# Attention and feed-forward kernel: the first norm's block moves ahead of the probabilities', half of which ScalarE issues

## Chip, cores and metric

One core of a Trainium2 chip. The metric is the device time of the whole program in microseconds (us), the median of several executions; lower is better.

## The reference, cut to what matters

For 32 batches with x and ctx of 512 x 512 float32:

```
k, v   = ctx @ Wk.T + bk, ctx @ Wv.T + bv
q      = layernorm(x) @ Wq.T + bq
x1     = x + softmax(q @ k.T) @ v
result = x1 + layernorm(x1) @ (W + up_aux @ lora_up @ lora_down @ down_aux).T + b
```

## The kernel before

A 512 x 512 matrix lies in SBUF as four tiles of 128 rows (j) or of 128 contracted columns (c). Each float32 product is three products of a rounded "hi" part and a "lo" rest, `product` (L871): hi x hi, hi x lo, lo x hi for each of four c, so 12 matmuls of 128x512 for a tile of output and 48 for a matrix. TensorE does five such matrices for a batch b, 240 matmuls, in this order: `g(0..3)` (xn times the merged weight Wq.T Wk, into gT), `v(0)`, `scores(0..3)`, `v(1..3)`, `ffn(0..3)` of batch b-1, `output(0..3)` (probabilities times v). g and v share the two PSUM banks bank_gv, ffn and output the two banks bank_af. So g(2) waits for `lo_of_g(0)`, g(3) for `lo_of_g(1)`, v(0) for `lo_of_g(2)` and v(1) for `lo_of_g(3)`; ffn(2) waits for `y_of(b-1, 0)`, output(0) for `y_of(b-1, 2)` and then, chunk by chunk, for `lo_of_p` and `lo_of_v`; g(0) takes its chunks as `lo_of_xn` delivers them (L946).

Three matrices must be transposed on the way: xn (the first norm, of batch b+1), p (the probabilities of b) and x1's norm (the second norm, of b-1). VectorE transposes 32x32 blocks (`turn_xn`, `turn_p`, `turn_x1`, one instruction for each j), and 16 DMAs of 64 KB (`move_blocks`, L243, issued at L250) bring the blocks to their place. Then ScalarE rounds the landed matrix to hi (`hi_of_xn` L416, `hi_of_p` L403, `hi_of_x1` L412), and GpSimd (xn, x1: L538, L543) or VectorE (p: L620) writes the lo over it. xn and x1 go through the one buffer x_blocks, p through p_blocks.

The layer norms: for x, `stats_of_x` and `dot_of_x` on VectorE for each tile j (`stats_and_dot`; the dot is x times a weight row, for the constant of the scores), then GpSimd's `rstd_of_x` once for all four tiles and `q_dot_bk_of`, then ScalarE's `norm_of_x` (L329) for each tile, which waits for that one offset. For x1, `x1_and_its_stats` (L712, VectorE) follows each output tile, then `rstd_of_x1` (GpSimd, one tile), `norm_of_x1` (ScalarE, L374), `turn_x1` (VectorE). GpSimd also adds the biases (`add_bv`, `add_b`) and makes lo of ctx (L533).

Everything is ordered by hand: each engine has one instruction stream, written out in its `step`, and waits on semaphores in that order. A step is one batch; `every_batch` (L220) does batch 0 alone, then a loop on the chip of ten turns of three batches, then batch 31. The step of b prepares x of b+1 and finishes x1 of b-1. All DMAs are issued by SyncE, in the order: x of b+1, moves of x1, ctx of b+1, moves of p, moves of xn, output of b-1.

The lines the prediction speaks of: VectorE's order around g in the step from L728: `turn_x1(b-1, 2)`, `lo_of_g(0)`, `turn_x1(b-1, 3)`, `stats_and_dot(0)`, `lo_of_g(1)`, `stats_and_dot(1)`, `lo_of_g(2)`, ...; at its end `lo_of_v(3)`, four `inverse_sum`, `y_of` 0 and 1, `lo_of_p` 0 to 3, `y_of` 2 and 3, then `x1_and_its_stats`. ScalarE (L377): `norm_of_x1` 2 and 3 between `hi_of_g` 0 and 1, `hi_of_g` 2 and 3, then `norm_of_x` 0 and 1, `hi_of_v(0)`, `probabilities`.

Of the kernel before, what the change touches and what calls it, by code (L numbers as in the profile page):

```python
# [17 lines left out]
def xattn_ffn_kernel(nc, x, ctxT, wq, wk, wkT, wvT, wT, bq, bk_column, bk, bv, b_ffn,  # L18
# [11 lines left out]
    with ExitStack() as stack:  # L30
# [28 lines left out]

        p_blocks = sb("p_blocks", [P, NQ, NT, NT, Q])  # L60
        x_blocks = sb("x_blocks", [P, NQ, NT, NT, Q])

# [9 lines left out]
        bq_rows, bk_rows = b_rows[:, :], bv_rows[:, :]  # L72
        wkT_raw = p_blocks[:, :, :, :, :].rearrange("p d c j r -> p d (c j r)")
        spare = x_blocks[:, :, :, :, :].rearrange("p d c j r -> p d (c j r)")
        up_sb, t1_sb, t2_sb = spare[0:UDIM, 0, :], spare[0:RANK, 1, :], spare[0:UDIM, 2, :]
# [144 lines left out]
        def every_batch(engine, step):  # L220
# [5 lines left out]
            step(B // 3, 1, last=True)  # L226

        block = stack.enter_context(nc.Block())

        @block.sync  # L230
        def _(sp):
# [11 lines left out]
            def move_blocks(blocks, whole, landed):  # L243


                for a in range(NQ):
                    for d in range(NQ):
                        to = full(whole[d * Q:(d + 1) * Q, :, :]).rearrange(
                            "p c (j a r) -> p (c j) a r", j=NT, a=NQ)[:, :, a, :]
                        sp.dma_start(to, blocks[a * Q:(a + 1) * Q, d, :, :, :].rearrange("p c j r -> p (c j) r")  # L250
                                     ).then_inc(landed, DMA)

# [25 lines left out]
            def step(third, slot, first=False, last=False):  # L278
                b = third * 3 + slot
                if not last:  # L280
                    if first:
                        sp.wait_ge(wf_lo_set, NT)
                    else:

                        sp.wait_ge(y_out, (b - 1) * NT * DMA + DMA)
                        sp.wait_ge(wv_lo_set, NT)
                    for j in range(NT):
                        load_x(b + 1, (slot + 1) % 3, j)
                if not first:
                    sp.wait_ge(x1_turned, count(b - 1, NT - 1))  # L290
                    move_blocks(x_blocks, x1T_lo, x1T_in)
                if not last:
                    sp.wait_ge(ctx_lo_set, count(b, NT - 1))
                    load_ctx(b + 1)
                if not first:
                    sp.wait_ge(p_turned, count(b - 1, NT - 1))
                    move_blocks(p_blocks, pT_lo, pT_in)
                if not last:
                    sp.wait_ge(g_done, count(b, NT - 1))
                    sp.wait_ge(xn_turned, count(b, NT - 1))  # L300
                    move_blocks(x_blocks, xnT_lo, xnT_in)
# [12 lines left out]
        def _(act):  # L314
# [3 lines left out]
            def norm_of_x(b, slot, j, first=False):  # L318

                if first:  # L320
                    act.wait_ge(offset_set, 1)
                    to = row[:, j, :]
                else:
                    act.wait_ge(offset_set, b + 1)
                    act.wait_ge(dot_set, count(b, NT - 1))
                    if j >= 2:
                        act.wait_ge(xn_turned, count(b - 1, j - 2))
                    to = row[:, 2 + j % 2, :]
                act.activation(to, x_sb[:, slot, j, :], ACT.Identity, bias=offset[:, j:j + 1],  # L329
                               scale=rstd[:, j:j + 1]).then_inc(xn_set, 1)  # L330
# [46 lines left out]
            def step(third, slot, first=False, last=False):  # L377
# [75 lines left out]
                probabilities(3)  # L453
                if not first and not last:
                    norm_of_x(b + 1, next_slot, 2)
                hi_of_v(1)
                if first:
                    first_hi_of_p(1)
                    norm_of_x(b + 1, next_slot, 0)
                    norm_of_x(b + 1, next_slot, 1)  # L460
                elif not last:
                    norm_of_x(b + 1, next_slot, 3)
# [35 lines left out]
        def _(pool):  # L498
# [76 lines left out]
            def step(third, slot, first=False, last=False):  # L575
                b = third * 3 + slot
                next_slot, past_slot = (slot + 1) % 3, (slot + 2) % 3
                if first:
# [3 lines left out]
                    q_dot_bk_of(b, slot)  # L582
                    pool.wait_ge(bias_in, 2 * DMA)
                else:
                    for j in range(NT):
                        add_b(b - 1, past_slot, j)
                if not last:
                    rstd_of_x(b + 1)
                    q_dot_bk_of(b + 1, next_slot)
                for j in range(NT):  # L590
                    add_bv(b, slot, j)
                if not first:
                    for c in range(NT):
                        lo_of_x1(b - 1, c)
                if not last:
                    for c in range(NT):
                        lo_of_ctx(b + 1, c)
                    lo_of_xn(b + 1, 0)
                rstd_of_x1(b, 0)
                if not last:  # L600
                    lo_of_xn(b + 1, 1)
                rstd_of_x1(b, 1)
                if not last:
                    lo_of_xn(b + 1, 2)
                    lo_of_xn(b + 1, 3)
                rstd_of_x1(b, 2)
                rstd_of_x1(b, 3)

# [5 lines left out]
        def _(dve):  # L614
# [22 lines left out]
            def dot_of_x(b, slot, j):  # L637
                if j:
                    dve.wait_ge(dot_set, count(b, j - 1))
                elif not (isinstance(b, int) and b == 0):  # L640
                    dve.wait_ge(dot_set, count(b - 1, NT - 1))
                dve.tensor_tensor_reduce(row[:, 2 + j % 2, :], x_sb[:, slot, j, :], u_rows[:, :], 1.0, 0.0,
# [6 lines left out]
            def turn_p(b, j):  # L649
                dve.wait_ge(p_set, count(b, j))  # L650
                turn(p_blocks, j, row[:, j % 2, :], p_turned)

            def turn_xn(b, j):
                dve.wait_ge(xn_set, count(b, j))
                turn(x_blocks, j, row[:, 2 + j % 2, :], xn_turned)

            def turn_x1(b, j):
                dve.wait_ge(xn1_set, count(b, j))
                if j == 0:

                    dve.wait_ge(xnT_in, (b + 1) * MOVES)
                turn(x_blocks, j, row[:, j % 2, :], x1_turned)

# [64 lines left out]
            def step(third, slot, first=False, last=False):  # L728
# [30 lines left out]

                def stats_and_dot(j):  # L760
                    if not last:
                        stats_of_x(b + 1, next_slot, j)
                        dot_of_x(b + 1, next_slot, j)

                def turn_next(j):
                    if not last:
                        if j == 0 and not first:

                            dve.wait_ge(x1T_in, b * MOVES)
                        if j == 0 and first:  # L770
# [16 lines left out]
                if not first:  # L787
                    stats_and_dot(1)
                else:
# [5 lines left out]
                if not first:  # L795
                    stats_and_dot(2)
                lo_of_g(3)
                if not first:
                    stats_and_dot(3)
                else:  # L800
                    wf_sums()
                lo_of_v(0)
                if first:
                    split_of_wf()
                maximum(0)
# [15 lines left out]
                if first:  # L821
                    first_lo_of_p(1)
                    for j in range(NT):
                        stats_and_dot(j)
                    turn_next(0)
                    turn_next(1)
                else:
                    turn_next(2)
                lo_of_v(2)
# [262 lines left out]
```

## Time and profile before

| | us |
|---|---|
| median of 3 runs (1919.59 to 1921.64) | 1920.61 |
| the profiled execution, its own time | 1916.23 |
| its span | 1914.3 |
| TensorE busy | 1822.0 |
| VectorE, GpSimd, ScalarE busy | 1184.7, 978.9, 745.4 |
| mean TensorE clock granted, share of full | 0.986 |

The span is the time from the first to the last instruction of the profiled execution; 1.9 us lie around it. Matmuls overlap, so their count times their own duration is more than the busy time: what a matmul costs in a row of them is the distance of two starts.

### The profile page before, as it was taken

The page shows a single profiled execution, that of the slowest core. Times are in us where ns is not written, and L with a number is a line of the kernel's source. Part 1 is how long each engine was busy: PE and PEld are TensorE (multiplying, and loading weights), DVE is VectorE, ACT ScalarE, POOL GpSimd, SP SyncE. Part 2 cuts the span into 40 slices and gives each one's busy share as a digit, 9 for nine tenths or more (in the row PEclk, how much of TensorE's full clock was granted, in tenths as well). Part 3 has the DMA queues.
Part 4 walks back from the last instruction along what each step waited for, and adds up shares of the span by engine and source line. Part 5 has one row for each costly group of instructions (what it writes and reads, how often), then busy time and mean ns, then how long its engine had stood idle before and what let it go on. Part 6 is the DMA issues. An engine that isn't in the chain of part 4 may idle for free.

```text
span 1914.3 us, 26081 instructions
## 1 busy us (share of the span) xinstructions
PE 1822.0 (95%) x7820; PEld 1468.7 (77%) x7820; DVE 1184.7 (62%) x2713; ACT 745.4 (39%) x1313; POOL 978.9 (51%) x1094
## 2 busy tenths in 40 slices
PE   7899999999999999999999999999999999999998
PEld 5677778777788777788777787777787777787787
DVE  5666555666656666556666655665656666556654
ACT  5344343443343433343433443433434433434431
POOL 3365454555454555454654554654545554545551
PEclk8989999999999999999999999999999999999999
DMA  5234544444444445444445454445444445444432
GB/s 182 64 90 114 123 99 108 100 113 117 107 113 110 94 113 123 101 119 89 113 108 130 98 122 82 113 114 110 112 107 101 110 118 110 110 110 99 113 74 66
DMA packets 843235, 205.53 MB, mean 107 GB/s; under 512 B 790794, under 2 KB 790794, under 8 KB 843168
## 3 DMA queue, kind: packets, MB, share of 16 engines
q1 hardware_dynamic: 843168, 204.90, 45.5%
q14 instruction: 57, 0.47, 0.1%
q8 instruction: 10, 0.16, 0.0%
HBM read 73.71 MB, written 33.55 MB: 56 GB/s over the span
## 4 chain that ended last, share of the span: by engine, by line
PE 42%; issue 26%; DVE 15%; POOL 12%; ACT 3%; SPq 1%; DMA 0%; DVEq 0%; POOLq 0%; ACTq 0%
PE bank_af L876 5%; PE bank_af L878 5%; PE bank_af L877 5%; PE bank_gv L876 5%; PE bank_gv L877 5%; PE bank_gv L878 5%; POOL ctx_lo L533 4%; PE bank_s L878 4%; PE bank_s L876 4%; PE bank_s L877 4%; POOL x1T_lo L543 3%; DVE stats L719 2%; DVE x_sb L716 2%; DVE stats L628 2%; DVE gT_lo L734 2%
## 5 line engine op out<-in xcount | busy, mean ns | idle before, releaser
L538 POOL TENSOR_TENSOR xnT_lo<-xnT_lo,xnT_hi 128x512 fp32r<-128x512 f32 x124 | 158.5, 1289 | 367.1 <-ACT xnT_hi L416 367.1
L876 PE MATMUL bank_gv<-xnT_hi,m_hi 128*128 128x512 f32 x512 | 216.1, 422 | 69.7 <-DVE gT_lo L734 41.3
L533 POOL TENSOR_TENSOR ctx_lo<-ctx_raw,ctx_hi 128x512 fp32r<-128x512 f32 x128 | 163.0, 1308 | 231.7 <-ACT ctx_hi L316 231.7
L646 DVE STREAM_TRANSPOSE x_blocks<-row 128x512 f32<-128x512 f32 x248 | 172.8, 697 | 129.2 <-ACT row L374 100.8
L620 DVE TENSOR_TENSOR v_lo<-bank_gv,v_hi 128x512 fp32r<-128x512 f32 x128 | 88.4, 691 | 218.5 <-ACT v_hi L388 218.5
L876 PE MATMUL bank_af<-v_hi,pT_hi 128*128 128x512 f32 x512 | 200.9, 392 | 8.0 <-DVE v_lo L620 5.4
L877 PE MATMUL bank_gv<-xnT_lo,m_hi 128*128 128x512 f32 x512 | 205.7, 402 | 0.0
L878 PE MATMUL bank_gv<-xnT_hi,m_lo 128*128 128x512 f32 x512 | 205.3, 401 | 0.0
L876 PE MATMUL bank_af<-wf_hi,x1T_hi 128*128 128x512 f32 x512 | 200.0, 391 | 1.9 <-DVE x1T_lo L620 1.9
L877 PE MATMUL bank_af<-v_lo,pT_hi 128*128 128x512 f32 x512 | 200.0, 391 | 0.0
L878 PE MATMUL bank_af<-v_hi,pT_lo 128*128 128x512 f32 x512 | 200.0, 391 | 0.0
L878 PE MATMUL bank_af<-wf_hi,x1T_lo 128*128 128x512 f32 x512 | 199.7, 390 | 0.0
L877 PE MATMUL bank_af<-wf_lo,x1T_hi 128*128 128x512 f32 x512 | 199.7, 390 | 0.0
L876 PE MATMUL bank_gv<-wv_hi,ctx_hi 128*128 128x512 f32 x512 | 199.6, 390 | 0.0
L876 PE MATMUL bank_s<-ctx_hi,gT_hi 128*128 128x512 f32 x512 | 199.3, 389 | 0.0
L878 PE MATMUL bank_gv<-wv_hi,ctx_lo 128*128 128x512 f32 x512 | 199.2, 389 | 0.0
L877 PE MATMUL bank_gv<-wv_lo,ctx_hi 128*128 128x512 f32 x512 | 199.2, 389 | 0.0
L878 PE MATMUL bank_s<-ctx_hi,gT_lo 128*128 128x512 f32 x512 | 199.2, 389 | 0.0
L877 PE MATMUL bank_s<-ctx_lo,gT_hi 128*128 128x512 f32 x512 | 199.2, 389 | 0.0
L876 PEld LDWEIGHTS bank_gv<-xnT_hi,m_hi 128*128 128x128 f32 x512 | 99.2, 194 | 129.3 <-DVE gT_lo L734 54.8
L416 ACT ACTIVATE xnT_hi<-xnT_lo 128x512 fp32r<-128x512 f32 x124 | 68.1, 620 | 268.8 <-DMA xnT_lo<-x_blocks 268.8
L563 POOL TENSOR_TENSOR x_sb<-x_sb,b_rows 128x512 f32<-128x512 f32 x128 | 169.8, 1359 | 2.3 <-issue 2.3
(118 smaller groups left out, 3653.9 us busy)
## 6 DMA issues: line engine op xcount, KB each, us to landing
x_sb<-in_x SPq DMA_DIRECT2D x128, 256.0 KB, 3.2
ctx_raw<-in_ctxT SPq DMA_DIRECT2D x32, 1024.0 KB, 5.4
out<-x_sb SPq DMA_DIRECT2D x128, 256.0 KB, 2.2
xnT_lo<-x_blocks SPq DMA_DIRECT2D x496, 64.0 KB, 2.1
x1T_lo<-x_blocks SPq DMA_DIRECT2D x496, 64.0 KB, 2.1
pT_lo<-p_blocks SPq DMA_DIRECT2D x496, 64.0 KB, 2.1
x_sb<-in_wq SPq DMA_DIRECT2D x4, 256.0 KB, 5.1
x_sb<-in_wk SPq DMA_DIRECT2D x4, 256.0 KB, 5.5
```

The costliest lines, as they stand in the source:

```text
L416: act.activation(xnT_hi[:, c, :], full(xnT_lo[:, c, :]), ACT.Identity).then_inc(xnT_hi_set, 1)
L533: pool.tensor_tensor(ctx_lo[:, c, :], ctx_raw[:, c, :], full(ctx_hi[:, c, :]), ALU.subtract).then_inc(ctx_lo_set, 1)
L538: pool.tensor_tensor(xnT_lo[:, c, :], full(xnT_lo[:, c, :]), full(xnT_hi[:, c, :]), ALU.subtract).then_inc(xnT_lo_set, 1)
L543: pool.tensor_tensor(x1T_lo[:, c, :], full(x1T_lo[:, c, :]), full(x1T_hi[:, c, :]), ALU.subtract).then_inc(x1T_lo_set, 1)
L563: pool.tensor_tensor(x_sb[:, slot, j, :], x_sb[:, slot, j, :], b_rows[:, :], ALU.add).then_inc(x1b_set, 1)
L620: dve.tensor_tensor(lo, whole, full(hi), ALU.subtract).then_inc(done, 1)
L628: dve.bn_stats(stats[:, j, :], x_sb[:, slot, j, :]).then_inc(stats_set, 1)
L646: dve.transpose(blocks[:, :, :, j, :], source.rearrange("p (c d r) -> p d c r", d=NQ, r=Q)).then_inc(done, 1)
L716: dve.scalar_tensor_tensor(x_sb[:, slot, j, :], bank_af[j % 2][:, :], inv_sum[:, j:j + 1], x_sb[:, slot, j, :], ALU.mult, ALU.add).then_in ...
L876: pe.matmul(bank_[:, :], l_hi, r_hi, start=(c == 0), stop=False)
L877: pe.matmul(bank_[:, :], l_hi, r_lo, start=False, stop=False)
L878: last = pe.matmul(bank_[:, :], l_lo, r_hi, start=False, stop=(c == NT - 1))
```

## The change

The buffers change partners: p and x1's norm share rows_blocks, xn has xn_blocks alone. `move_blocks` takes the issuing engine and a range of quadrants. SyncE's order becomes x, ctx, moves of x1, moves of xn, the first half of the moves of p, output; ScalarE issues the other half of p's moves after `hi_of_v(2)`. `stats_and_dot` is split; the stats of the next batch stand two by two ahead of `lo_of_g(1)` and `lo_of_g(2)`, the turns of xn between and behind the last lows of g, the dots among the lows of v. ScalarE norms x between `hi_of_g` 1 and `hi_of_v(0)` and makes hi of xn right after `hi_of_v(3)`. GpSimd makes lo of xn before `q_dot_bk_of` and before lo of ctx, and the four `rstd_of_x1` stand alone at its end. The first batch keeps an order like the old one.

The diff, cut to its core:

```diff
-        p_blocks = sb("p_blocks", [P, NQ, NT, NT, Q])
-        x_blocks = sb("x_blocks", [P, NQ, NT, NT, Q])
+        rows_blocks = sb("rows_blocks", [P, NQ, NT, NT, Q])
+        xn_blocks = sb("xn_blocks", [P, NQ, NT, NT, Q])
...
+        def move_blocks(engine, blocks, whole, landed, quadrants=range(NQ)):
+            for a in quadrants:
+                for d in range(NQ):
...
@@ SyncE, step
                 if not first:
-                    sp.wait_ge(x1_turned, count(b - 1, NT - 1))
-                    move_blocks(x_blocks, x1T_lo, x1T_in)
-                if not last:
                     sp.wait_ge(ctx_lo_set, count(b, NT - 1))
                     load_ctx(b + 1)
                 if not first:
-                    sp.wait_ge(p_turned, count(b - 1, NT - 1))
-                    move_blocks(p_blocks, pT_lo, pT_in)
+                    sp.wait_ge(x1_turned, count(b - 1, NT - 1))
+                    move_blocks(sp, rows_blocks, x1T_lo, x1T_in)
                 if not last:
                     sp.wait_ge(g_done, count(b, NT - 1))
                     sp.wait_ge(xn_turned, count(b, NT - 1))
-                    move_blocks(x_blocks, xnT_lo, xnT_in)
+                    move_blocks(sp, xn_blocks, xnT_lo, xnT_in)
+                if not first:
+                    sp.wait_ge(p_turned, count(b - 1, NT - 1))
+                    move_blocks(sp, rows_blocks, pT_lo, pT_in, range(0, NQ // 2))
@@ ScalarE, norm_of_x and step
-                    act.wait_ge(dot_set, count(b, NT - 1))
+                    act.wait_ge(dot_set, count(b - 1, NT - 1))
...
+                elif not last:
+                    norm_of_x(b + 1, next_slot, 0)
                 hi_of_g(2)
+                if not first and not last:
+                    norm_of_x(b + 1, next_slot, 1)
+                    norm_of_x(b + 1, next_slot, 2)
                 hi_of_g(3)
...
                 elif not last:
-                    norm_of_x(b + 1, next_slot, 0)
-                    norm_of_x(b + 1, next_slot, 1)
+                    norm_of_x(b + 1, next_slot, 3)
                 hi_of_v(0)
...
                 hi_of_v(2)
...
+                else:
+                    act.wait_ge(p_turned, count(b - 1, NT - 1))
+                    move_blocks(act, rows_blocks, pT_lo, pT_in, range(NQ // 2, NQ))
                 hi_of_v(3)
+                if not first and not last:
+                    for c in range(NT):
+                        hi_of_xn(c)
...
                 if not first:
                     for c in range(NT):
                         hi_of_p(c)
-                if not last:
+                if first:
                     for c in range(NT):
                         hi_of_xn(c)
@@ GpSimd, step, batches 1 to 30
                     for j in range(NT):
                         add_b(b - 1, past_slot, j)
+                    if not last:
+                        rstd_of_x(b + 1)
+                    for j in range(NT):
+                        add_bv(b, slot, j)
+                    for c in range(NT):
+                        lo_of_x1(b - 1, c)
+                    if not last:
+                        for c in range(NT):
+                            lo_of_xn(b + 1, c)
                 if not last:
-                    rstd_of_x(b + 1)
                     q_dot_bk_of(b + 1, next_slot)
+                    for c in range(NT):
+                        lo_of_ctx(b + 1, c)
...
                 for j in range(NT):
-                    add_bv(b, slot, j)
...
-                    lo_of_xn(b + 1, 0)
-                rstd_of_x1(b, 0)
-                if not last:
-                    lo_of_xn(b + 1, 1)
-                rstd_of_x1(b, 1)
...
+                    rstd_of_x1(b, j)
@@ VectorE, turns and step
             def turn_p(b, j):
                 dve.wait_ge(p_set, count(b, j))
+                if j == 0:
+                    dve.wait_ge(x1T_in, b * MOVES)
...
             def turn_x1(b, j):
                 dve.wait_ge(xn1_set, count(b, j))
-                if j == 0:
-                    dve.wait_ge(xnT_in, (b + 1) * MOVES)
+                if j == 0 and not (isinstance(b, int) and b == 0):
+                    dve.wait_ge(pT_in, b * MOVES)
...
+                def stats_of_next(j):
                     if not last:
+                        if j == 0:
+                            dve.wait_ge(q_dot_set, b + 1)
                         stats_of_x(b + 1, next_slot, j)
+                def dot_of_next(j):
+                    if not last:
                         dot_of_x(b + 1, next_slot, j)
...
                     turn_x1(b - 1, 3)
-                    stats_and_dot(0)
+                    stats_of_next(0)
+                    stats_of_next(1)
...
                 lo_of_g(1)
-                    stats_and_dot(1)
+                    stats_of_next(2)
+                    stats_of_next(3)
...
                 lo_of_g(2)
-                    stats_and_dot(2)
+                    turn_next(0)
                 lo_of_g(3)
-                    stats_and_dot(3)
+                    turn_next(1)
...
                 lo_of_v(0)
+                    turn_next(2)
+                    turn_next(3)
...
                     turn_p(b, 0)
-                    turn_next(0)
                 maximum(2)
                     turn_p(b, 1)
-                    turn_next(1)
...
                 lo_of_v(1)
-                    turn_next(2)
+                    dot_of_next(0)
                 lo_of_v(2)
-                    turn_next(3)
+                    dot_of_next(1)
+                    dot_of_next(2)
                 lo_of_v(3)
+                    dot_of_next(3)
```

## Rows read from the trace of the kernel before

**Rows 1.** The page, busy time of each engine.
```profile
PE 1822.0 (95%) x7820; PEld 1468.7 (77%) x7820; DVE 1184.7 (62%) x2713; ACT 745.4 (39%) x1313; POOL 978.9 (51%) x1094
```

**Rows 2.** TensorE waits: whom for, us in total, times, longest.
```profile
PE bank_gv L876 <- DVE gT_lo L734: 41.3, 29, 2.4
PE bank_gv L876 <- POOL xnT_lo L538: 26.6, 63, 5.1
```

**Rows 3.** Timeline of TensorE: start us, us, engine, line; idle before.
```profile
99.08 0.79 PE L876 MATMUL bank_gv<-xnT_hi,m_hi 128*128 128x512 f32 x1 [5.10 <-POOL xnT_lo L538]
...
913.55 0.39 PE L876 MATMUL bank_gv<-xnT_hi,m_hi 128*128 128x512 f32 x1
...
924.20 0.50 PE L876 MATMUL bank_gv<-xnT_hi,m_hi 128*128 128x512 f32 x1 [1.07 <-DVE gT_lo L734]
...
927.05 0.39 PE L876 MATMUL bank_gv<-wv_hi,ctx_hi 128*128 128x512 f32 x1
...
979.62 0.50 PE L876 MATMUL bank_gv<-xnT_hi,m_hi 128*128 128x512 f32 x1 [2.16 <-DVE gT_lo L734]
...
1837.74 0.39 PE L876 MATMUL bank_gv<-xnT_hi,m_hi 128*128 128x512 f32 x1
```

**Rows 4.** Windows of TensorE: us, busy (matmuls), granted clock, DMA share, GB/s.
```profile
924.30:928.00 3.70, 3.70 (x17) 1.00 0.59 102
979.70:984.50 4.80, 4.80 (x14) 0.64 0.38 66
99.10:107.00 7.90, 7.16 (x15) 0.51 0.17 59
```

**Rows 5.** Timeline of VectorE, the same batch, and the start of a loop turn.
```profile
905.64 0.75 DVE L716 SCALAR_TENSOR_TENSOR x_sb<-bank_af,inv_sum,x_sb 128x512 f32<-128x512 f32 x1 [2.09 <-PE bank_af L878]
...
916.32 0.71 DVE L716 SCALAR_TENSOR_TENSOR x_sb<-bank_af,inv_sum,x_sb 128x512 f32<-128x512 f32 x1
...
920.14 0.71 DVE L646 STREAM_TRANSPOSE x_blocks<-row 128x512 f32<-128x512 f32 x1 [0.39 <-ACT row L374]
920.77 0.65 DVE L628 BATCH_NORM_STATS2 stats<-x_sb 128x6 f32<-128x512 f32 x1
...
921.94 1.53 DVE L642 CUSTOM_DVE_ANT_0 row<-x_sb,u_rows 128x512 f32<-128x512 f32 x1
...
923.41 0.74 DVE L734 SCALAR_TENSOR_TENSOR gT_lo<-bank_gv,g_bias,gT_hi 128x512 fp32r<-128x512 f32 x1
...
930.14 0.68 DVE L642 CUSTOM_DVE_ANT_0 row<-x_sb,u_rows 128x512 f32<-128x512 f32 x1
...
978.22 0.71 DVE L646 STREAM_TRANSPOSE x_blocks<-row 128x512 f32<-128x512 f32 x1 [2.80 <-issue]
```

**Rows 6.** Timeline of ScalarE.
```profile
919.29 0.82 ACT L374 ACTIVATE row<-x_sb,offset,rstd 128x512 f32<-128x512 f32 x1 [0.35 <-POOL offset L552]
...
927.25 0.69 ACT L383 ACTIVATE gT_hi<-bank_gv,g_bias 128x512 fp32r<-128x512 f32 x1 [3.39 <-PE bank_gv L878]
932.11 1.52 ACT L329 ACTIVATE row<-x_sb,offset,rstd 128x512 f32<-128x512 f32 x2 [4.17 <-POOL offset L517]
...
955.65 2.20 ACT L403 ACTIVATE pT_hi<-pT_lo 128x512 fp32r<-128x512 f32 x4 [3.96 <-DMA pT_lo<-p_blocks]
```

**Rows 7.** Timeline of GpSimd; its first row is of the setup.
```profile
12.15 3.40 POOL L508 TENSOR_TENSOR v_lo<-x_sb,v_hi 128x512 fp32r<-128x512 f32 x2
...
931.94 0.20 POOL L521 TENSOR_TENSOR q_mean<-minus_mean,sum_u 128x4 f32<-128x4 f32 x1
...
950.21 5.05 POOL L533 TENSOR_TENSOR ctx_lo<-ctx_raw,ctx_hi 128x512 fp32r<-128x512 f32 x4 [7.09 <-ACT ctx_hi L316]
```

**Rows 8.** Timeline of SyncE's DMA queue.
```profile
943.44 10.70 SPq L250 DMA_DIRECT2D pT_lo<-p_blocks  x16
```

**Rows 9.** VectorE: a low of the setup, the four lows of the probabilities.
```profile
14.33 1.77 DVE L620 TENSOR_TENSOR v_lo<-x_sb,v_hi 128x512 fp32r<-128x512 f32 x1
...
956.32 2.50 DVE L620 TENSOR_TENSOR pT_lo<-pT_lo,pT_hi 128x512 fp32r<-128x512 f32 x4 [1.17 <-ACT pT_hi L403]
```

More of the change, by code:

```diff
@@ L72, in xattn_ffn_kernel @@
         bq_rows, bk_rows = b_rows[:, :], bv_rows[:, :]
-        wkT_raw = p_blocks[:, :, :, :, :].rearrange("p d c j r -> p d (c j r)")
-        spare = x_blocks[:, :, :, :, :].rearrange("p d c j r -> p d (c j r)")
+        wkT_raw = rows_blocks[:, :, :, :, :].rearrange("p d c j r -> p d (c j r)")
+        spare = xn_blocks[:, :, :, :, :].rearrange("p d c j r -> p d (c j r)")
         up_sb, t1_sb, t2_sb = spare[0:UDIM, 0, :], spare[0:RANK, 1, :], spare[0:UDIM, 2, :]
@@ L226, in every_batch @@
             step(B // 3, 1, last=True)
+        def move_blocks(engine, blocks, whole, landed, quadrants=range(NQ)):
+            for a in quadrants:
+                for d in range(NQ):
+                    to = full(whole[d * Q:(d + 1) * Q, :, :]).rearrange(
+                        "p c (j a r) -> p (c j) a r", j=NT, a=NQ)[:, :, a, :]
+                    engine.dma_start(to, blocks[a * Q:(a + 1) * Q, d, :, :, :].rearrange("p c j r -> p (c j) r")
+                                     ).then_inc(landed, DMA)
         block = stack.enter_context(nc.Block())
@@ L241, in load_ctx @@
                              ).then_inc(ctx_in, DMA)
[L243 to L251, printed above, removed]
             load_x(0, 0, 0)
@@ L288, in step @@
                         load_x(b + 1, (slot + 1) % 3, j)
-                if not first:
-                    sp.wait_ge(x1_turned, count(b - 1, NT - 1))
-                    move_blocks(x_blocks, x1T_lo, x1T_in)
-                if not last:
                     sp.wait_ge(ctx_lo_set, count(b, NT - 1))
@@ L453, in step @@
                 probabilities(3)
-                if not first and not last:
-                    norm_of_x(b + 1, next_slot, 2)
                 hi_of_v(1)
@@ L460, in step @@
                     norm_of_x(b + 1, next_slot, 1)
-                elif not last:
-                    norm_of_x(b + 1, next_slot, 3)
                 hi_of_v(2)
@@ L586, in step @@
                         add_b(b - 1, past_slot, j)
-                if not last:
-                    rstd_of_x(b + 1)
-                    q_dot_bk_of(b + 1, next_slot)
-                for j in range(NT):
-                    add_bv(b, slot, j)
-                if not first:
+                    if not last:
+                        rstd_of_x(b + 1)
+                    for j in range(NT):
+                        add_bv(b, slot, j)
                     for c in range(NT):
                         lo_of_x1(b - 1, c)
+                    if not last:
+                        for c in range(NT):
+                            lo_of_xn(b + 1, c)
                 if not last:
+                    q_dot_bk_of(b + 1, next_slot)
                     for c in range(NT):
                         lo_of_ctx(b + 1, c)
-                    lo_of_xn(b + 1, 0)
-                rstd_of_x1(b, 0)
-                if not last:
-                    lo_of_xn(b + 1, 1)
-                rstd_of_x1(b, 1)
[L603 to L607, printed above, removed]
+                if first:
+                    for c in range(NT):
+                        lo_of_xn(b + 1, c)
+                for j in range(NT):
+                    rstd_of_x1(b, j)
             every_batch(pool, step)
@@ L640, in dot_of_x @@
                 elif not (isinstance(b, int) and b == 0):
-                    dve.wait_ge(dot_set, count(b - 1, NT - 1))
+                    dve.wait_ge(xn_turned, count(b - 1, NT - 1))
                 dve.tensor_tensor_reduce(row[:, 2 + j % 2, :], x_sb[:, slot, j, :], u_rows[:, :], 1.0, 0.0,
@@ L650, in turn_p @@
                 dve.wait_ge(p_set, count(b, j))
-                turn(p_blocks, j, row[:, j % 2, :], p_turned)
+                if j == 0:
+                    dve.wait_ge(x1T_in, b * MOVES)
+                turn(rows_blocks, j, row[:, j % 2, :], p_turned)
             def turn_xn(b, j):
                 dve.wait_ge(xn_set, count(b, j))
-                turn(x_blocks, j, row[:, 2 + j % 2, :], xn_turned)
+                turn(xn_blocks, j, row[:, 2 + j % 2, :], xn_turned)
             def turn_x1(b, j):
                 dve.wait_ge(xn1_set, count(b, j))
-                if j == 0:
-                    dve.wait_ge(xnT_in, (b + 1) * MOVES)
-                turn(x_blocks, j, row[:, j % 2, :], x1_turned)
+                if j == 0 and not (isinstance(b, int) and b == 0):
+                    dve.wait_ge(pT_in, b * MOVES)
+                turn(rows_blocks, j, row[:, j % 2, :], x1_turned)
             def y_of(b, slot, j):
@@ L758, in first_lo_of_p @@
                     lo_of(pT_lo[:, :, tile(j)], spread(bank_s[j]), pT_hi[:, :, tile(j)], pT_lo_set)
-                def stats_and_dot(j):
+                def stats_of_next(j):
                     if not last:
+                        if j == 0:
+                            dve.wait_ge(q_dot_set, b + 1)
                         stats_of_x(b + 1, next_slot, j)
+                def dot_of_next(j):
+                    if not last:
                         dot_of_x(b + 1, next_slot, j)
@@ L767, in turn_next @@
                         if j == 0 and not first:
-                            dve.wait_ge(x1T_in, b * MOVES)
+                            dve.wait_ge(xnT_in, b * MOVES)
                         if j == 0 and first:
@@ L804, in step @@
                     split_of_wf()
+                else:
+                    turn_next(2)
+                    turn_next(3)
                 maximum(0)
@@ L823, in step @@
                     for j in range(NT):
-                        stats_and_dot(j)
+                        stats_of_next(j)
                     turn_next(0)
@@ L838, in step @@
                     turn_next(3)
+                    for j in range(NT):
+                        dot_of_next(j)
+                else:
+                    dot_of_next(3)
                 for j in range(NT):
```

## The prediction

> **What bounds the kernel now.** I read the page first: TensorE is busy 1822.0 of 1914.3 us [rows 1], so it sets the time, and only what it waits for can be won or lost: the other engines are to be seen as busy for a half to two thirds of the span. Its waits name two causes in the steady part: lo of gT, 41.3 us, and lo of xn, 26.6 us [rows 2]. Then I laid the timelines of the five engines over one batch beside each other, and windows for the clock. G is the start of its g(0), 913.55 [rows 3]; times without a name are us after G. V is the start of v(0).
>
> A pure product of 12 matmuls takes 2.72 us: from the restart of g(3) at 924.20 to v(0) at 927.05 it is 2.85 with a restart's 0.11 and rounding [rows 3]. So g should take 10.88 and the batch 20 x 2.72 = 54.40. V stands at 13.50 instead: 2.6 us of waits in g. The 30 periods from 99.08 to 1837.74 [rows 3] last 57.96 each, 3.56 over the floor. In the first batch of a loop turn VectorE stands still 2.80 us with no releaser [rows 5], TensorE waits 2.16 us for gT_lo at 979.62 [rows 3], and behind that the granted clock is 0.64 over 4.8 us [rows 4]: 14 matmuls take 4.8 us where 14 x 0.2267 = 3.2 would do, with V some 1.8 us later by the clock alone. After the usual idle of 1.07 us it stayed at full [rows 3, 4].
>
> **What the change removes.** Lo of xn is made before the next g(0), so the xn wait goes (about 1.2 per batch). GpSimd no longer puts a 1.25 us lo of xn between the second norm's scales, so the x1 chain is faster. Follow it. x1 of tile 0 starts at 905.64, G - 7.91 [rows 5]; the tiles follow each 2.72, the last at G + 0.25. From there to ScalarE's norm is 2.97 (916.32 to 919.29) [rows 5, 6], to the turn 0.85 more (920.14). Tile 3's norm is ready at 3.2, stands behind hi_of_g(0) (2.72 + 0.20, for hi follows the product by 0.20: 927.25 against 927.05 [rows 3, 6]; some 0.6 long) and starts at 3.5; its turn at 4.35, not 6.6 as now. A turn takes 0.63, a tile's stats 1.17 [rows 5]. Two stats end at 7.3; lo_of_g(1) then, and lo to TensorE is 0.79 (923.41 to 924.20): g(3) may start at 8.1, its turn is 8.16. The gT_lo wait of g(3) goes as well. The slow dot of 1.53 leaves this place.
>
> **What it adds, first place: v(0).** norm_of_x(0) now stands ahead of hi_of_g(2), and it needs the one offset of all four tiles, so stats 2 and 3, which VectorE does after lo_of_g(1). Queued behind it on ScalarE is the hi that lets v(0) into its bank. lo_of_g(1) 7.3 to 8.0, two stats to 10.3; from the end of the last stats to ScalarE's norm is 1.97 (930.14 to 932.11) [rows 5, 6]: norm at 12.3, 0.71 long, hi_of_g(2) 13.0, lo 0.7 later (955.65 to 956.32 [rows 6, 9]), TensorE at 14.5. v(0) could start at 10.88: a wait of 3.6 us, in every one of the 30 batches. Then the clock. Idle of 2.16 led to 1.8 lost; idle of 5.10 to a granted 0.51 over 7.9 us, some 3.5 lost [rows 4]. Mine is nearest to the first but above it, so 1.8, with 0 and 3.5 as ends; I put it ahead of V, so that what follows counts from V at full clock.
>
> **Second place: ffn(2).** ScalarE issues eight DMAs after hi_of_v(2), at V + 19.7 (seven products, 19.0, the 0.20 and a hi of some 0.5; p is turned by V + 16.4, where SyncE's moves start now, 943.44 [rows 3, 8]). No ScalarE issue is in the trace; SyncE's 16 take 10.70, 0.67 each [rows 8]. I take 0.67, with 0 as one end and twice that as the other. So hi_of_v(3) starts at V + 25.1 instead of 22.0, lo_of_v(3) at 25.7, dot(3), the four inverse sums (0.35), y_of(0). The dot meets GpSimd's lo of xn, which ScalarE now feeds from V + 25.6: a dot beside GpSimd's large add took 1.53, alone 0.68 [rows 5]. y_of(0) starts at V + 28.2, ffn(2) at 29.0; it was free to start at 27.2: 1.8.
>
> **Third place: output(0).** ScalarE does four hi of xn, of ctx and of p one after the other, 2.20 for four [rows 6]: hi of p at V + 29.8 (now 28.6). GpSimd makes lo of xn from 26.3 to 31.7, four small ones (0.20 each, some 1.0 with gaps), and lo of ctx, 5.05 for four, to 37.8 [rows 7]. Now it is idle while VectorE makes lo of p (ctx is finished at 955.3), and four take 2.50 [rows 9]. Beside GpSimd's two-input work a low of VectorE took 1.77 (14.33, against GpSimd's 12.15 to 15.55) [rows 7, 9]. With one of the four in GpSimd's gap: 1.6, 0.6, 1.6, 1.6 from 30.5, to 35.9; y_of(2) after them, output(0) at 36.7. After ffn(2)'s wait TensorE would come at 34.4: 2.3 more. The two waits make 4.1 beyond 32.64, where output(0) stands now; a clock drop in the first is swallowed by the second. The ends: with free issues the first is gone and y_of(2) comes at 32.5, 0.65 left; with 1.34 per issue while both queues run, 2 more. The Trainium skill (SBUF - State Buffer, Who interferes with whom) says that a VectorE instruction with two SBUF inputs contends with a GpSimd one that reads SBUF, and that the second to issue blocks fully. By it a low could wait for a whole GpSimd instruction (5.05 / 4) and take 1.9 at worst, which would make three lows 0.9 longer than my sum; the trace's 1.53 and 1.77 agree with it.
>
> **What costs nothing, and its cover.** SyncE's moves: x1 from 5 to 15.7 after G (landed 17.2, the first turn of p waits for them at 24: cover 7); xn from the last turn, some 21.4, to 32.1, then half of p from V + 16.4 to 21.7, all landed before ScalarE takes them. The moves of p now end at V + 27.1 and hid as well, so that half of them leaves SyncE wins nothing on TensorE. The wait of turn_x1(0) for p's landing (V + 26.6) is met 13 us ahead. q_dot of b+1 is done 30 us before the scores' shift wants it, lo of ctx 15 us before the next v(0). The output is written from V + 37 and x of b+2 lands about when the next g begins, 5 us before its stats.
>
> **The sum.** A usual batch: 14.5 + 1.8 + 36.7 + 10.9 = 63.9. The first of a turn: VectorE's 2.80 makes turn 2 end at 5.6; lo_of_g(0) lets g(2) start 0.95 late, lo_of_g(1) g(3) another 0.95, all later ones 1.9: 65.8. Mean (2 x 63.9 + 65.8) / 3 = 64.5, against 57.96: 6.5 x 30 = 196. Batch 0 loses four dots (2.7) ahead of the turns of xn, whose lateness shows as 5.10 at 99.08 [rows 3]: 3 back. So +193: the profiled execution's own 1916.2 (span 1914.3) would be 2109; on the median of 1920.6, 4 above it, 2114 us.
>
> **Rivals.** (A) ScalarE's issues cost it next to nothing. Nothing in the trace prices them; only SyncE's speak against. Then 54.4 + 3.6 + 1.8 + 0.65 and 0.65 of a turn's start: 61.1, +94 - 3: 2012. With the clock at full as well, 59.3: 1958. (B) Both queues' issues take turns, 1.34 each while SyncE is still at its half: +2 per batch, 2174. For it: the two stretches overlap by 2 us and more. The Trainium skill (Perfetto Trace Analysis, DMA Instruction - HWDGE) says that an issue holds a shared descriptor generator, its span beginning with a wait for the lock; no run here shows it yet. (C) The other side: v(0)'s wait is small, and the waits in g are a net win. The place is ScalarE's norm_of_x(0). Even with free issues and no clock loss, the batch is 54.4 plus that wait plus 1.3, and 57.96 is reached at a wait of 2.3: the point from which it decides is the offset at ScalarE by 11.0, not 12.3. If it were there at 10.0, the wait would be 1.3 and the mean batch 57.0: -29, 1892. Against it: every step of the chain is a row, and the code fixes their order. For it: the three conditions are each possible, and 1.3 us is not much over a chain of ten steps. (D) No net effect: A, a full clock, and that wait at 2.3: 1921.
>
> **How the numbers follow.** The forecast 0.58, A 0.22, B 0.11, C 0.06, D 0.03. A change under 0.2% can't be told from none here. The forecast, A and B are all slower: 0.91 in sum; C gives faster, 0.06; D the same, 0.03. The range takes A (but its full-clock corner) and B with the clock's upper end cut: 1975 to 2190.
>
> **What would show it.** Right: v(0) waits some 3.6 us for gT_lo in each batch, with ScalarE idle for the offset (L329's row) between hi_of_g 1 and 2; a low clock behind it; no xnT_lo wait; ffn(2) and output(0) wait for y_of; lows of p of 1.5 and more. ScalarE's eight issues in a row of 0.67. Wrong: TensorE busy as before with v(0) on time, issues of 0.1, or lows of p still at 0.62.

## The result

The changed kernel took 2045.24 us in the median (2043.08 to 2048.26), 1.0654 times the time before (95% interval 1.0635 to 1.0672): slower by 125 us where 193 were forecast, inside the range of 1975 to 2190. In the later comparisons the kernel before had medians of 1917.0 to 1917.6.

The page of the changed kernel, TensorE's busy time and the DMA queues (q10 is ScalarE's), which answer to [rows 1]:

```profile
PE 1860.1 (91%) x7820; PEld 1493.2 (73%) x7820; DVE 1242.5 (61%) x2713; ACT 740.9 (36%) x1313; POOL 1022.6 (50%) x1094
...
q1 hardware_dynamic: 712224, 188.63, 38.6%
q10 hardware_dynamic: 130944, 16.27, 4.8%
```

What TensorE waited for, to be read against [rows 2]:

```profile
PE bank_gv L900 <- DVE gT_lo L744: 112.7, 49, 3.3
PE bank_af L900 <- DVE x_sb L677: 43.9, 30, 2.6
```

The wait for xn's lo is gone but for one of 4.2 us ahead of batch 1; the wait for gT's lo has grown from 41.3 to 112.7 us, and a wait for y_of (x_sb, on bank_af) of 43.9 is new. The timelines of one batch show where. Its g(0) starts at 973.4. TensorE:

```profile
987.66 0.77 PE L900 MATMUL bank_gv<-wv_hi,ctx_hi 128*128 128x512 f32 x1 [3.16 <-DVE gT_lo L744]
...
1018.10 0.50 PE L900 MATMUL bank_af<-wf_hi,x1T_hi 128*128 128x512 f32 x1 [1.45 <-DVE x_sb L677]
...
1023.72 0.50 PE L900 MATMUL bank_af<-v_hi,pT_hi 128*128 128x512 f32 x1
```

ScalarE and its DMA queue (ACTq), which answer to [rows 6]:

```profile
985.34 0.81 ACT L329 ACTIVATE row<-x_sb,offset,rstd 128x512 f32<-128x512 f32 x1 [5.64 <-POOL offset L523]
986.06 0.67 ACT L383 ACTIVATE gT_hi<-bank_gv,g_bias 128x512 fp32r<-128x512 f32 x1
...
1008.53 5.57 ACTq L236 DMA_DIRECT2D pT_lo<-rows_blocks  x8
...
1014.15 0.60 ACT L388 ACTIVATE v_hi<-bank_gv 128x512 fp32r<-128x512 f32 x1 [5.03 <-issue]
```

VectorE, against [rows 5, 9]:

```profile
980.69 0.74 DVE L744 SCALAR_TENSOR_TENSOR gT_lo<-bank_gv,g_bias,gT_hi 128x512 fp32r<-128x512 f32 x1
...
986.76 0.75 DVE L744 SCALAR_TENSOR_TENSOR gT_lo<-bank_gv,g_bias,gT_hi 128x512 fp32r<-128x512 f32 x1 [2.98 <-ACT gT_hi L383]
...
1015.39 1.80 DVE L649 CUSTOM_DVE_ANT_0 row<-x_sb,u_rows 128x512 f32<-128x512 f32 x1
...
1017.38 1.26 DVE L677 TENSOR_TENSOR x_sb<-bank_af,x_sb 128x512 f32<-128x512 f32 x2
...
1019.46 3.60 DVE L626 TENSOR_TENSOR pT_lo<-pT_lo,pT_hi 128x512 fp32r<-128x512 f32 x4 [0.82 <-ACT pT_hi L403]
```

The second of these four lows by itself:

```profile
1020.07 1.78 DVE L626 TENSOR_TENSOR pT_lo<-pT_lo,pT_hi 128x512 fp32r<-128x512 f32 x1
```

GpSimd, against [rows 7]:

```profile
1015.35 5.96 POOL L544 TENSOR_TENSOR xnT_lo<-xnT_lo,xnT_hi 128x512 fp32r<-128x512 f32 x4 [10.03 <-ACT xnT_hi L416]
1021.27 0.64 POOL L527 TENSOR_TENSOR q_mean<-minus_mean,sum_u 128x4 f32<-128x4 f32 x1
1021.99 0.53 POOL L530 TENSOR_TENSOR q_centred<-q_mean,dot_u 128x4 f32<-128x4 f32 x1
1022.60 0.52 POOL L532 TENSOR_TENSOR q_scaled<-q_centred,rstd 128x4 f32<-128x4 f32 x1
1023.20 0.20 POOL L534 TENSOR_TENSOR q_dot_bk<-q_scaled,bqbk 128x4 f32<-128x4 f32 x1
1023.35 5.05 POOL L539 TENSOR_TENSOR ctx_lo<-ctx_raw,ctx_hi 128x512 fp32r<-128x512 f32 x4
```

The last of those four lows of xn by itself:

```profile
1019.54 1.76 POOL L544 TENSOR_TENSOR xnT_lo<-xnT_lo,xnT_hi 128x512 fp32r<-128x512 f32 x1
```

And two windows of TensorE, behind the wait for v(0) and behind the wait for ffn(2), against [rows 4]:

```profile
987.50:991.10 3.60, 3.44 (x9) 0.53 0.43 75
1018.10:1024.00 5.90, 5.90 (x25) 1.00 0.24 89
```

The reader is to see this. ScalarE sat 5.64 us until the first norm's offset came, while g(2) had long been finished; hi_of_g(2) is its next instruction (986.06), its lo is 0.70 later, v(0) another 0.90. TensorE was idle 3.16 us, and the next eight matmuls ran at half clock: their starts are 0.43 apart instead of 0.23 (the window with a ninth shows 0.53). On the other side of the batch ScalarE had nothing but DMA issues for 5.57 us, hi_of_v(3) came late, the dot met lo of xn on GpSimd (1.80 instead of 0.68), and TensorE was idle 1.45 before ffn(2). Output(0) (1023.72) has no wait of note: the lows of p took 3.60 for four, not 5.4.

The usual batch lasts 61.4 us from g(0) to g(0), the mean of the 30 is 62.37 (97.27 to 1968.37), against 57.96 before: 132 us. At both ends together 5 us came back, which leaves the 127 by which the profiled span grew (1914.3 to 2041.3).

### The profile page after: what moved, and what is told of

Same layout as the page of the kernel before. It is cut to its first block, busy times and chain, and to the rows that moved or that the text cites. A ratio compares the mean times of both kernels' runs of the same rounds, so it can differ in the third digit from the quotient of the medians.

```text
span 2041.3 us, 26122 instructions
## 1 busy us (share of the span) xinstructions
PE 1860.1 (91%) x7820; PEld 1493.2 (73%) x7820; DVE 1242.5 (61%) x2713; ACT 740.9 (36%) x1313; POOL 1022.6 (50%) x1094
## 4 chain that ended last, share of the span: by engine, by line
PE 62%; DVE 16%; issue 7%; ACTq 7%; ACT 4%; POOL 2%; SPq 1%; DVEq 0%; DMA 0%; POOLq 0%
PE bank_af L900 9%; PE bank_af L901 8%; PE bank_af L902 8%; ACTq L236 7%; PE bank_gv L900 6%; PE bank_s L900 6%; PE bank_gv L902 6%; PE bank_s L901 6%; PE bank_gv L901 6%; PE bank_s L902 6%; DVE stats L634 4%; DVE row L649 3%; DVE gT_lo L744 2%; ACT v_hi L388 2%; POOL rstd L520 2%
## 5 line engine op out<-in xcount | busy, mean ns | idle before, releaser
L544 POOL TENSOR_TENSOR xnT_lo<-xnT_lo,xnT_hi 128x512 fp32r<-128x512 f32 x124 | 183.7, 1511 | 305.2 <-ACT xnT_hi L416 305.2
L549 POOL TENSOR_TENSOR x1T_lo<-x1T_lo,x1T_hi 128x512 fp32r<-128x512 f32 x124 | 157.7, 1295 | 311.8 <-ACT x1T_hi L412 311.8
L900 PE MATMUL bank_gv<-wv_hi,ctx_hi 128*128 128x512 f32 x512 | 217.7, 425 | 94.5 <-DVE gT_lo L744 94.5
L374 ACT ACTIVATE row<-x_sb,offset,rstd 128x512 f32<-128x512 f32 x128 | 104.1, 814 | 401.7 <-POOL offset L558 401.7
L900 PE MATMUL bank_af<-wf_hi,x1T_hi 128*128 128x512 f32 x512 | 204.0, 398 | 45.8 <-DVE x_sb L677 43.9
L900 PE MATMUL bank_gv<-xnT_hi,m_hi 128*128 128x512 f32 x512 | 204.8, 400 | 24.1 <-DVE gT_lo L744 18.1
L902 PE MATMUL bank_gv<-wv_hi,ctx_lo 128*128 128x512 f32 x512 | 217.1, 424 | 0.0
L901 PE MATMUL bank_gv<-wv_lo,ctx_hi 128*128 128x512 f32 x512 | 215.4, 421 | 0.0
L653 DVE STREAM_TRANSPOSE rows_blocks<-row 128x512 f32<-128x512 f32 x248 | 174.8, 705 | 46.4 <-ACT row L374 27.1
L901 PE MATMUL bank_gv<-xnT_lo,m_hi 128*128 128x512 f32 x512 | 201.3, 393 | 0.0
L329 ACT ACTIVATE row<-x_sb,offset,rstd 128x512 f32<-128x512 f32 x128 | 103.4, 811 | 267.2 <-POOL offset L523 197.2
L900 PEld LDWEIGHTS bank_gv<-wv_hi,ctx_hi 128*128 128x128 f32 x512 | 104.3, 204 | 128.6 <-issue 107.1
```

What stands on the lines that cost most here:

```text
L374: act.activation(row[:, j % 2, :], x_sb[:, slot, j, :], ACT.Identity, bias=offset1[:, j:j + 1], scale=rstd1[:, j:j + 1]).then_inc(xn1_set, 1)
L544: pool.tensor_tensor(xnT_lo[:, c, :], full(xnT_lo[:, c, :]), full(xnT_hi[:, c, :]), ALU.subtract).then_inc(xnT_lo_set, 1)
L549: pool.tensor_tensor(x1T_lo[:, c, :], full(x1T_lo[:, c, :]), full(x1T_hi[:, c, :]), ALU.subtract).then_inc(x1T_lo_set, 1)
L653: dve.transpose(blocks[:, :, :, j, :], source.rearrange("p (c d r) -> p d c r", d=NQ, r=Q)).then_inc(done, 1)
L900: pe.matmul(bank_[:, :], l_hi, r_hi, start=(c == 0), stop=False)
L901: pe.matmul(bank_[:, :], l_hi, r_lo, start=False, stop=False)
```

## The experiments

**1. One swap on ScalarE.**

```diff
-                elif not last:
-                    norm_of_x(b + 1, next_slot, 0)
                 hi_of_g(2)
                 if not first and not last:
+                    norm_of_x(b + 1, next_slot, 0)
                     norm_of_x(b + 1, next_slot, 1)
```

> The changed kernel with one swap on ScalarE: hi_of_g(2) ahead of norm_of_x(0). Theory (v(0) waits because its hi is queued behind the first norm's offset): the wait before v(0) falls from 3.3 to about 0.3 us, because lo_of_g(2) can start when VectorE has done its stats at G + 10.3, and the low clock of 1.8 us behind it goes as well; ffn(2) still waits 1.6. 30 x 4.8 = 143 us less: about 1900. Rival (the wait comes from VectorE's own stats ahead of lo_of_g(2), not from ScalarE's order): v(0) still waits 2 us or more, 2010 to 2045.

Measured: 1904.39 us (1902.30 to 1907.31), 0.9933 times the kernel before (0.9917 to 0.9950). TensorE's waits:

```profile
PE bank_af L899 <- DVE x_sb L676: 42.1, 30, 2.3
PE bank_gv L899 <- DVE gT_lo L743: 17.5, 19, 3.6
```

The 112.7 us of waits for gT's lo are 17.5; the wait of ffn(2) stays. Moving one instruction behind another took 141 us off and turned the loss into a gain of 0.7%, which is small but clear of the interval. The place of the v(0) wait is thereby shown: it was ScalarE's order. VectorE's stats ahead of lo_of_g(2), the rival, leave little: in the usual batch v(0) starts 11.2 after G, with at most 0.11 of idle before it, and the 17.5 us are nearly all waits within g, in batch 1 and in the first batches of the loop's turns.

**2. All moves of p on SyncE, and 3. the same with lo of ctx after the lows of p.** Experiment 2 is the first two parts, experiment 3 adds the last:

```diff
@@ SyncE
-                    move_blocks(sp, rows_blocks, pT_lo, pT_in, range(0, NQ // 2))
+                    move_blocks(sp, rows_blocks, pT_lo, pT_in)
@@ ScalarE, after hi_of_v(2)
-                else:
-                    act.wait_ge(p_turned, count(b - 1, NT - 1))
-                    move_blocks(act, rows_blocks, pT_lo, pT_in, range(NQ // 2, NQ))
@@ GpSimd
                     q_dot_bk_of(b + 1, next_slot)
+                    if not first:
+                        pool.wait_ge(pT_lo_set, count(b, NT - 1))
                     for c in range(NT):
                         lo_of_ctx(b + 1, c)
```

> The changed kernel with all 16 moves of the probabilities on SyncE, none on ScalarE. Theory: hi_of_v(3) comes 3 us earlier, the wait of ffn(2) (1.6) goes: 48 us less, 1997, unless the lows of p now meet GpSimd's lo of ctx in full (hi of p comes at V + 28.6 with its landing, lo of ctx from V + 29.5), 4 x 1.6 instead of 3.6 us, and output(0) then waits about 2 us for y_of: 2045 to 2060. Rival (the DMA issues cost nothing, ffn(2) waits for another reason): the wait of ffn(2) stays at 1.6, 2045.

> The kernel with all p moves on SyncE, and GpSimd waits for the last lo of p before its four lo of ctx, so that VectorE and GpSimd do not do two-input work at once there. Theory (the lows of p are slowed by GpSimd's lo of ctx): the lows of p take 2.5 us for four again, output(0) does not wait, 1997 or the time of the kernel without this wait less 30 x what output(0) waits there. Rival (no contention): the lows of p take the same in both kernels and so does the program, or it is slower by what GpSimd is late with the second norm's scales, up to 1 us per batch.

Measured: 2087.59 (1.0892 times before; 1.0867 to 1.0917) and 1987.88 (1.0368; 1.0351 to 1.0385). The first is beyond its expectation. VectorE's groups by form, the lows of p (busy us, mean ns of one | idle before), first of experiment 2, then of 3:

```profile
L623 DVE TENSOR_TENSOR pT_lo<-pT_lo,pT_hi 128x512 fp32r<-128x512 f32 x124 | 154.3, 1303 | 44.8 <-ACT pT_hi L403 44.8
```

```profile
L625 DVE TENSOR_TENSOR pT_lo<-pT_lo,pT_hi 128x512 fp32r<-128x512 f32 x124 | 77.5, 685 | 44.4 <-ACT pT_hi L403 44.4
```

What TensorE waited for, experiment 2, then 3:

```profile
PE bank_af L897 <- DVE x_sb L674: 73.5, 31, 4.4
```

```profile
PE bank_af L899 <- DVE x_sb L676: 5.0, 9, 0.9
```

A low of p takes 1303 ns on average beside lo of ctx and 685 without it. That alone is worth 100 us here, so the contention is real. The mean hides its form: in the usual batch the four lows start 0.61, 0.60 and 1.70 apart, two are not held at all, and the two that are take 1.78 and 1.76. Output(0) waited 1.94 in the usual batch of experiment 2, restart included. The run exceeded its expectation in part because in seven batches TensorE was idle 4.3 us there, with a half clock behind it; these seven cost some 24 us more than the others, of the 28 by which it lies beyond. In five of the seven the clock had stayed full behind v(0). Experiment 3 against experiment 5 below, which differ only in who issues half of p's moves, shows the ffn(2) term by itself: 55 us, 1.8 a batch, as forecast. The rival (issues cost nothing) is out.

**4. All moves of p on ScalarE.** SyncE issues none of them, ScalarE 16.

```diff
-                    sp.wait_ge(p_turned, count(b - 1, NT - 1))
-                    move_blocks(sp, rows_blocks, pT_lo, pT_in, range(0, NQ // 2))
...
-                    move_blocks(act, rows_blocks, pT_lo, pT_in, range(NQ // 2, NQ))
+                    move_blocks(act, rows_blocks, pT_lo, pT_in, range(NQ))
```

> The changed kernel with all 16 moves of the probabilities on ScalarE. Theory (each issue holds ScalarE for 0.67 us): hi_of_v(3) 5.4 us later, ffn(2) waits 1.6 + 5.4 = 7 us with a low clock behind it, the rest behind it follows: 2045 + 30 x 5.4 to 8 = 2205 to 2285. Rival (a fixed cost of changing queues, or a shared generator, not the number of issues): the wait of ffn(2) grows by less than 3 us, under 2140.

Measured: 2268.65 (1.1842; 1.1822 to 1.1861), within the theory. TensorE's wait:

```profile
PE bank_af L897 <- DVE x_sb L674: 207.1, 31, 7.6
```

207.1 us over 31 waits is 6.7 a batch, against 1.5 with eight issues and none with no issue: 5.2 more for eight more issues, 0.65 each. The cost goes by the number of issues; the sixteen take 10.80 us on ScalarE's queue.

**5. The changed kernel, lo of ctx late, nothing else.** The edit of experiment 3 alone.

> The changed kernel (half of p's moves on ScalarE) with GpSimd's lo of ctx after the lows of p. In the changed kernel three of the four lows fall between lo of xn and lo of ctx and only one waits, so theory: the lows still take 3.6 us for four, nothing on TensorE's path changes, 2045 within 10 us. Rival (the lows of p do hold output(0) there): at least 20 us faster.

Measured: 2042.45 (1.0647; 1.0631 to 1.0664), as before the edit. The lows take 950 ns on average in both. So in the changed kernel lo of ctx was not what they met: here too only the second of the four is long (1.78), beside the last lo of xn.

**6. Three repairs together:** the edits of experiments 1 and 3, so the swap, p on SyncE, lo of ctx late.

> The changed kernel with three repairs together: hi_of_g(2) ahead of norm_of_x(0) on ScalarE, all p moves on SyncE, lo of ctx after the lows of p. Theory: neither v(0) nor ffn(2) nor output(0) waits more than 0.9 us, the waits of 1.3 for ffn(2) in the run with the swap alone (1904) go: 1904 - 30 x 1.8 = 1850, and faster than the kernel before the change. Rival (with less waiting, another wait takes the place, the second norm's chain for g(2) and g(3) or the landing of p): 1880 or more.

Measured: 1959.93 (1.0212; 1.0195 to 1.0230). This expectation failed by 110 us. Timelines of SyncE's queue, of ScalarE at its first hi of p, and of TensorE at output(0):

```profile
1022.37 10.67 SPq L236 DMA_DIRECT2D xnT_lo<-xn_blocks  x16
1033.08 10.72 SPq L236 DMA_DIRECT2D pT_lo<-rows_blocks  x16
```

```profile
1045.32 2.19 ACT L403 ACTIVATE pT_hi<-pT_lo 128x512 fp32r<-128x512 f32 x4 [4.82 <-DMA pT_lo<-rows_blocks]
```

```profile
1049.14 0.50 PE L898 MATMUL bank_af<-v_hi,pT_hi 128*128 128x512 f32 x1 [2.55 <-DVE x_sb L675]
```

SyncE is busy without a gap: xn's moves hold it until 1033.04, p's until 1043.80, and ScalarE, free since 1040.5, waits 4.82 us until the last of them has landed. TensorE is idle 2.5 to 2.6 us before output(0) in 28 batches, and in half of these the clock fell behind it. With v(0) no longer late, the moves of xn end later in the batch, and there is no room for 16 more. The rival named the landing of p, and it was right.

**7. The swap, a quarter of p's moves on ScalarE, lo of ctx late.** The edits of experiment 1 and 5, and:

```diff
-                    move_blocks(sp, rows_blocks, pT_lo, pT_in, range(0, NQ // 2))
+                    move_blocks(sp, rows_blocks, pT_lo, pT_in, range(0, NQ - 1))
...
-                    move_blocks(act, rows_blocks, pT_lo, pT_in, range(NQ // 2, NQ))
+                    move_blocks(act, rows_blocks, pT_lo, pT_in, range(NQ - 1, NQ))
```

> The changed kernel with the swap on ScalarE (hi_of_g(2) first), a quarter of p's moves on ScalarE and 12 on SyncE, lo of ctx after the lows of p. Theory: SyncE's queue is what was late in the run with all 16 on it (xn's moves end at V + 19, then 16 x 0.67 to V + 30, landed 31.4, output(0) waited 2.6); with 12 they land at V + 28.7, so output(0) does not wait, and four issues on ScalarE leave ffn(2) on time: 1904 - 30 x 1.5 = about 1860. Rival (it is not the landing but GpSimd's or VectorE's order): output(0) still waits 1.5 us or more, 1915 or more.

Measured: 1863.27 (0.9711; 0.9696 to 0.9726). The cause found in 6 holds: with four moves fewer in SyncE's queue output(0) waits 4.2 us in sum instead of 79.2.

**8. The kernel before, with half of p's moves on ScalarE as the only edit, and 9. the same with a quarter** (NQ - 1 in place of NQ // 2).

```diff
-                    move_blocks(p_blocks, pT_lo, pT_in)
+                    move_blocks(sp, p_blocks, pT_lo, pT_in, range(0, NQ // 2))
@@ ScalarE, after hi_of_v(2)
+                else:
+                    act.wait_ge(p_turned, count(b - 1, NT - 1))
+                    move_blocks(act, p_blocks, pT_lo, pT_in, range(NQ // 2, NQ))
```

> The kernel before the change, with only this part of it: half of p's moves issued from ScalarE after hi_of_v(2). Theory: hi_of_v(3) comes 3.1 us later and ffn(2) waits some 0.4 us; the moves of xn start 5.4 us earlier, so lo of xn is made before g(0) and its 1.2 us go, and with them GpSimd's lo of xn leaves the second norm's chain, so the gT_lo wait shrinks too: 1860 to 1895. Rival (ScalarE's issues are a loss by themselves): slower than 1917 by 30 x 0.4 or more.

> The kernel before the change with a quarter of p's moves (4) issued from ScalarE after hi_of_v(2), 12 from SyncE. With half (8) the run was 1871 and one wait was left, 1.0 us (1.16 with its restart) for output(0), because hi of ctx came late on ScalarE and the lows of p (5.07 us for four) met lo of ctx on GpSimd. Theory: hi_of_v(3) is only 0.5 us late, lo of ctx is ahead of most lows of p, output(0) waits less than 0.3: 1871 - 30 x 1 = about 1840. Rival (p's landing, now 2.7 us later by SyncE, holds the lows): output(0) waits as long, 1870 or more.

Measured: 1871.44 (0.9757; 0.9742 to 0.9772) and 1833.12 (0.9561; 0.9547 to 0.9575), the fastest of all. In experiment 8 the halves of p's moves overlap on the two queues, and the lows meet lo of ctx: two of the four take 1.78 and 1.77, and output(0) waits 1.0 us in a batch. Timelines of SyncE's queue, ScalarE's queue and VectorE:

```profile
1035.58 5.33 SPq L233 DMA_DIRECT2D pT_lo<-p_blocks  x8
```

```profile
1038.44 5.56 ACTq L233 DMA_DIRECT2D pT_lo<-p_blocks  x8
```

```profile
1047.28 5.07 DVE L621 TENSOR_TENSOR pT_lo<-pT_lo,pT_hi 128x512 fp32r<-128x512 f32 x4
```

TensorE's waits in experiment 9:

```profile
PE bank_gv L877 <- DVE gT_lo L735: 11.7, 17, 1.6
PE bank_gv L877 <- POOL xnT_lo L539: 5.8, 3, 5.1
```

Of 41.3 and 26.6 us [rows 2] 11.7 and 5.8 are left, and the usual batch lasts 54.56 us, over a floor of 54.40. The one part of the change that relieves SyncE is worth 2.4% as it stands, and 4.4% at half its size, where the order of the rest is left alone. The new order adds nothing to it: experiment 7, with all its repairs, is 30 us slower than experiment 9 (a usual batch of 55.3, the first of a turn 57.4 against 56.1, batch 1 63.8 against 59.1). SyncE's 12 moves of p take 8.05 us where 16 took 10.70 [rows 8], xn's moves follow them at once, and so lo of xn comes earlier. GpSimd's last two, in the batch of [rows 3, 7] before the change (G at 913.55) and in one of experiment 9 (G at 1041.05):

```profile
914.13 2.52 POOL L538 TENSOR_TENSOR xnT_lo<-xnT_lo,xnT_hi 128x512 fp32r<-128x512 f32 x2
```

```profile
1039.01 2.55 POOL L539 TENSOR_TENSOR xnT_lo<-xnT_lo,xnT_hi 128x512 fp32r<-128x512 f32 x2
```

They end 3.1 after G before and 0.5 after it here, TensorE no longer stops in g(0), the second norm's scales between the lows come sooner, and lo_of_g(0) starts 3.6 after G instead of 5.5.

## Why the prediction came out as it did

**The gain: right.** The waits for xn's lo are gone from the steady part, and the second norm's chain is as fast as worked out: lo_of_g(1) starts at G + 7.3 (980.69), as forecast.

**v(0): right in place, 0.3 us too high.** The wait with its restart is 3.32, forecast 3.6; the steps are 12.0, 12.7, 13.4 and 14.3 after G against 12.3, 13.0, 13.7 and 14.5. GpSimd's power for four tiles took 1.02 where the row before had 1.34. Experiment 1 shows the cause.

**The clock: 0.3 us too high in the mean, and not the same in every batch.** The forecast took 1.8 us for every batch; its own rows give 1.6 (4.8 less 3.2 [rows 4]). Of 29 batches (all of the loop but batch 1), 21 lost 1.5 to 1.6 us at 1.2 GHz behind 3.16 of idle, four lost 2.7 to 2.9, and in four the clock stayed at 2.4 GHz. One of those four, from 913.67 to 973.37, took 59.7 us against the usual 61.4.

**ffn(2): right.** It came 1.6 late for 1.8 (idle of 1.45 and the step to it), with eight issues of ScalarE in 5.57 us for 5.35 that began with hi_of_v(2) at 1008.53 and not behind it, and a dot of 1.80 for 1.53. Experiments 3 and 4 size the cost per issue from both sides, 0.65 to 0.7. Rival A (free issues) is out. Rival B is out too: the Trainium skill (Perfetto Trace Analysis, DMA Instruction - HWDGE) tells of a lock on a shared generator ahead of each issue, by which issues of both queues would take turns; in experiment 1 eight of SyncE's and eight of ScalarE's ran in the same 5.7 us, and took hardly longer than the 5.35 of eight alone:

```profile
1002.70 5.68 SPq L236 DMA_DIRECT2D pT_lo<-rows_blocks  x8
```

```profile
1002.63 5.44 ACTq L236 DMA_DIRECT2D pT_lo<-rows_blocks  x8
```

No turn of 1.34 an issue shows in these durations.

**output(0): the step that failed.** The term "1.6, 0.6, 1.6, 1.6 from 30.5, to 35.9", 2.3 us a batch, was mis-sized: it measured 0.1. The price of a low that is held was about right (1.78 here and in experiment 8, for 1.6), but I let three of four be held, and only one was, the second. The rows give the order: the first low was issued at 1019.46, ahead of GpSimd's last lo of xn (1019.54), and took its usual 0.69; GpSimd's took 1.76 instead of 1.30. The second low (1020.07) was issued behind that one and took 1.78. Lo of xn ended at 1021.3, and the last two lows were over at 1023.06, before lo of ctx began at 1023.35. The sum had lo of ctx begin 1.4 us earlier, mostly because it gave GpSimd's four small instructions 1.0 us; they lasted 2.1, three of them taking 0.52 to 0.64 instead of 0.20. The chain of y_of(2) was then just on time (1022.98 for a start at 1023.72). The Trainium skill (SBUF - State Buffer, Who interferes with whom) calls the port pair that VectorE and GpSimd share an exclusive lock, with the order of issue deciding who blocks; these rows agree with it on both sides, the 1.78 of VectorE and the 1.76 and 0.64 of GpSimd, and I had applied it to VectorE alone.

Times 30, the 2.2 us of this term are 66 us, and the miss is 66 us too (127 measured for 193). That the two are equal is luck: v(0), the clock and ffn(2) were each 0.2 to 0.3 us a batch too high as well; against them stand the restarts of 0.11 us behind each wait, which the sum left out, the first batches of a turn, on average 2.5 us over a usual one where 1.9 was summed, and batch 1.

**"Half of them leaves SyncE wins nothing": right for this kernel, and wrong as a reading of the part.** In the changed kernel it is hidden by the late v(0); without that wait (experiment 6 against 7) or in the old order (8, 9) SyncE's queue of 48 issues of 0.67, 32 us of a batch of 57, decides when the moves of p land (6, 7) or when lo of xn is made (8, 9).

**The ends of the run: the forecast's 3 us are not shown.** The first g(0) came 1.8 us earlier (97.27 for 99.08), and 3.6 us more came back behind batch 30, which was not forecast. Against both stands batch 1, which was summed as any first batch of a turn with 65.8 and took 69.57: its g(0) runs at half clock, and its g(2) waits 3.3 us with half clock behind it.

## To carry to other kernels

Before an instruction is moved ahead of another in a hand-made order, follow what the moved one waits for, to its last producer: here one norm's wait for a value of all four tiles held the hi of another product, and undoing it gave back 141 us, more than the 125 that the whole change had lost. A DMA issue is work of the engine that issues it, some 0.67 us here, so a full queue is worth relieving, but by as few issues as the receiving engine has time for: in the kernel before, four were better than eight (1833 us for 1871). A reordering is to be tested apart from the relief that comes with it: here the relief alone was the faster kernel. When one wait is removed, the queue it hid (SyncE's in experiment 6) has to be laid out again before the saved time is counted.

## What the hardware showed beyond expectation

Two DMA queues issuing at once cost each other nearly nothing: 0.67 us an issue for SyncE alone and 0.68 for ScalarE alone (experiment 4), 0.67 to 0.71 together. A short instruction of GpSimd can be held as a long one can: its 128x4 instructions of 0.20 us took up to 0.64 while VectorE ran its two-input lows. And the same idle did not always end in the same clock. Behind some 3.16 us it fell 25 of 29 times (24 to 26 of 29 in experiments 2 to 5); behind 2.5 to 2.6 us (experiment 6) 14 of 28 times; behind 1.3 to 1.9 us before ffn(2) or output(0) 2 of 78 times (one of 28 in experiment 1, one of 22 in experiment 2, none of 28 in the changed kernel).
